# Last feed-forward of a two-layer decoder: the first part's relu outputs are kept in SBUF, and the second part no longer repeats the up-projection

## The edit

In the first part ACT now takes each group out of PSUM with a relu, 128x1024, into `kept`, an SBUF tensor of 128 KB per partition that holds all 32 groups in f32; DVE takes the maxima from there, and it is the relu that frees a PSUM pair. Since `kept` fills SBUF, much else shares places: the scaled, raised and rounded x lie in the last quarter of `kept`, the up-projection's weights and the down-projection's lie in the same place (the latter are fetched in two halves when the last reads of the former are done), and in the second part the raised and the rounded values lie where `xT` was.

- `partition_all_reduce` is gone in both places. `everywhere` multiplies the identity by the column of maxima (DVE, 128x128), PE multiplies that by ones (one f32 matmul), and DVE takes the maximum of the result.
- The scaled copy of x moves from ACT to GpSimd (`tensor_scalar`, 128x1024, eight times).
- In the second part there is no up-projection and no relu. ACT makes two squares of 128x1024 per group, DVE rounds a group with two instructions of 128x1024, PE adds eight matmuls of the down-projection. `kept` is overwritten in place. The order is written out: in blocks n = 1 to 3 `fin` of the block before comes behind the groups k = 1, 2, 4, 5 and `apply` behind k = 2, 4, 5, 6; the last block's four `fin` and `apply` stand behind everything.
- The three semaphores of the norms are now one set for the whole kernel, with counts that run on (`so_far`); the other stages are the same else.

```diff
+        kept = sb("kept", [P, NB, NG, WIDE])
+        weights = sb("weights", [P, 2, NG * KD * P], BF16)
...
+                for h in range(2):
+                    eng.wait_ge(up_full, (NB - 1) * NG + (h + 1) * NG // 2)
+                    eng.dma_start(weights[:, h, :].rearrange("p (c n) -> p c n", c=D // P),
+                                  rows[:, :, h * NG * P:(h + 1) * NG * P]).then_inc(w_loaded[h], 16)
...
-                    if use >= 3:
-                        eng.wait_ge(up_free, use - 2)
+                    if use >= 3:
+                        eng.wait_ge(up_kept, use - 2)
...
+                def spread_top(n, bank):
+                    eng.wait_ge(topped, 3 * n - 1)
+                    eng.matmul(bank, ones[:, :], diag[:, :], start=True, stop=True).then_inc(spread, 1)
...
-                for c in range(B):
-                    scale_x(c)
-                    if c >= 1:
-                        copy_x(c - 1)
-                copy_x(B - 1)
+                raise_x(0)
+                raise_x(1)
+                copy_x(0)
+                copy_x(1)
+                raise_x(2)
+                raise_x(3)
+                for n in range(NB):
+                    for k in range(NG):
+                        use = n * NG + k
+                        eng.wait_ge(up_full, use + 1)
+                        eng.activation(kept[:, n, k, :], pairs[use % 3].rearrange("p j n -> p (j n)"), ACT.Relu).then_inc(up_kept, 1)
+                        if n < NB - 1 and k in (4, 6):
+                            copy_x(2 * n + 2 + (k == 6))
+                        if n < NB - 2 and k in (5, 7):
+                            raise_x(2 * n + 4 + (k == 7))
...
+                def everywhere(n, bank, top, source):
+                    eng.tensor_reduce(amax[:, top:top + 1], source, AX.X, ALU.max).then_inc(topped, 1)
+                    eng.wait_ge(topped, 3 * n - 2)
+                    eng.tensor_scalar(diag[:, :], g.ident[:, :], amax[:, top:top + 1], None, ALU.mult).then_inc(topped, 1)
+                    eng.wait_ge(spread, n)
+                    eng.tensor_reduce(scaled[:, top:top + 1], bank, AX.X, ALU.max).then_inc(topped, 1)
...
-                    eng.wait_ge(up_full, use + 1)
-                    eng.tensor_reduce(hmax[:, use:use + 1], pairs[use % 3].rearrange("p j n -> p (j n)"), AX.X,
-                                      ALU.max).then_inc(up_free, 1)
+                    eng.wait_ge(up_kept, use + 1)
+                    eng.tensor_reduce(hmax[:, use:use + 1], kept[:, n, k, :], AX.X, ALU.max).then_inc(up_max, 1)
...
-                eng.partition_all_reduce(scaled[:, 0:1], amax[:, 0:1], P, RED.max).then_inc(reduced, 1)
...
+                for c in range(B):
+                    if c == 0:
+                        eng.wait_ge(w8.linked, 6)
+                    if c >= 2:
+                        eng.wait_ge(xrounded, c - 1)
+                    eng.tensor_scalar(value[c % 2], x_of(c), w8.inverse[:, 0:1], None, ALU.mult).then_inc(valued, 1)
...
-                    eng.activation(relu[z][:, :], g.R[:, plan.buf("R", b, "up", m), :], ACT.Relu,
-                                   scale=scaled[:, 2:3]).then_inc(relued, 1)
...
-                    eng.activation(value[z][:, :], relu[z][:, :], ACT.Square)
-                    eng.activation(raised[z][:, :], relu[z][:, :], ACT.Square, scale=2.0 ** (UP // 2)).then_inc(squared, 1)
+                    if u >= RING:
+                        wait_rounded(eng, u - RING)
+                    eng.activation(raised[u % RING], group, ACT.Square, scale=raise_root)
+                    eng.activation(group, group, ACT.Square, scale=root).then_inc(squared, 1)
...
+                    eng.wait_ge(squared, u + 1)
+                    eng.scalar_tensor_tensor(group, raise_to, LEAST, group, ALU.max, ALU.subtract).then_inc(linked, 1)
+                    links += 1
+                    if u >= RING:
+                        eng.wait_ge(downed, u - RING + 1)
+                    eng.wait_ge(linked, links)
+                    eng.scalar_tensor_tensor(hidden[u % RING], raise_to, LEAST, group, ALU.max, ALU.subtract).then_inc(rounded_v, 1)
+                    if n and k in FINS:
+                        fin(n - 1, FINS[k])
+                    if n and k in APPLIES:
+                        apply(n - 1, APPLIES[k])
+                for t in range(TILES):
+                    fin(NB - 1, t)
+                    if t:
+                        apply(NB - 1, t - 1)
+                apply(NB - 1, TILES - 1)
```

More of the change, by code:

```diff
@@ L58, in __init__ @@
         self.buffer = {r: {} for r in rings}
-        total = {e: 0 for e in events}
+        total = {e: so_far.get(e, 0) for e in events}
         for b, jobs in self.slots:
@@ L2099, in fp8_ffn_1 @@
     HT = 4 * KD
-    LAG = 3
-    NP = 4
-    NZ = 3
-    def slot(prev, nxt):
-        jobs = []
-        for m in range(HT // 2):
-            jobs.append(("up", 0, m))
-            if m >= LAG:
-                jobs.append(("down", 0, m - LAG))
-            elif prev:
-                jobs.append(("down", -1, HT // 2 + m - LAG))
-            if prev and m in (3, 4):
-                jobs.append(("fin", -1, m - 3))
-            if prev and m in (6, 7):
-                jobs.append(("apply", -1, m - 6))
-        return jobs
-    tail = [("down", 0, m) for m in range(HT // 2 - LAG, HT // 2)]
-    tail += [("fin", 0, 0), ("fin", 0, 1), ("apply", 0, 0), ("apply", 0, 1)]
-    plan = Plan(
-        [], [slot(c > 0, c < B - 1) for c in range(B)], tail,
-        events={"full": {"up": 1}, "relu": {"up": 1}, "square": {"up": 1}, "round": {"up": 1}, "down": {"down": 1},
-                "sum": {"fin": 1}, "link": {"up": 1, "fin": STATISTICS_STEPS, "apply": 1},
-                "stats": {"fin": 1}, "rooting": {"fin": POOL_ROOT_STEPS}, "root": {"fin": 1}},
-        rings={"R": (4, ("up",)), "H": (NP, ("up",)), "Z": (NZ, ("up",))})
+    NG = HT // 2
+    NB = B * S // BANK
+    WIDE = 2 * BANK
+    TILES = BANK // P
+    RING = 4
+    FINS = {1: 0, 2: 1, 4: 2, 5: 3}
+    APPLIES = {2: 0, 4: 1, 5: 2, 6: 3}
     with ExitStack() as mem:
@@ L2152, in _, with x_of @@
+        value = [last[:, i, :] for i in range(2)]
+        raised, rounded = ([last[:, at, :].bitcast(BF16)[:, i * WIDE:(i + 1) * WIDE] for i in range(2)] for at in (2, 3))
+        def x_of(c):
+            return g.x[:, c * QT * D:(c + 1) * QT * D]
+        with nc.Block() as block:
             @block.sync
@@ L2279, in fp8_ffn_1 @@
[L2279 to L2302 removed]
+                eng.memset(ones[:, :], 1.0).then_inc(filled, 1)
@@ new lines, in x_tile, with accumulator, _ @@
+        def x_tile(n, t):
+            return g.x[:, (TILES * n + t) * D:(TILES * n + t + 1) * D]
+        def accumulator(n, t):
+            return (g.S if n % 2 else g.R)[:, t, :]
+        with nc.Block() as block:
+            @block.tensor
+            def _(eng):
+                for u in range(NB * NG):
+                    n, k = divmod(u, NG)
+                    if k == 0 and n >= 2:
+                        eng.wait_ge(summed, TILES * (n - 1))
+                    if u in (0, NG // 2):
+                        eng.wait_ge(w_loaded[u // (NG // 2)], 32)
+                    wait_rounded(eng, u)
+                    h, m = divmod(2 * k, NG)
+                    for t in range(TILES):
@@ new lines, in _, with fin, apply @@
+            @block.vector
+            def _(eng):
+                def fin(n, t):
+                    eng.wait_ge(downed, NG * (n + 1))
+                    eng.scalar_tensor_tensor(x_tile(n, t), accumulator(n, t), scaled[:, 1:2], x_tile(n, t),
+                                             ALU.mult, ALU.add).then_inc(summed, 1)
+                    eng.wait_ge(summed, TILES * n + t + 1)
+                    if n:
+                        eng.wait_ge(applied_v, TILES * (n - 1) + t + 1)
+                    norm_statistics(eng, stats, TILES * n + t, x_tile(n, t), st[t]).then_inc(gathered, 1)
+                def apply(n, t):
+                    eng.wait_ge(rooted, before["root"] + TILES * n + t + 1)
+                    norm_apply(eng, x_tile(n, t), x_tile(n, t), st[t]).then_inc(applied_v, 1)
+                links = 0
+                for u in range(NB * NG):
+                    n, k = divmod(u, NG)
+                    group, raise_to = kept[:, n, k, :], raised[u % RING]
+                    eng.wait_ge(squared, u + 1)
[9 more added lines that the diff above has]
+                        apply(n - 1, APPLIES[k])
+                for t in range(TILES):
+                    fin(NB - 1, t)
+                    if t:
+                        apply(NB - 1, t - 1)
+                apply(NB - 1, TILES - 1)
@@ new lines, in _, with root_of @@
+            @block.gpsimd
+            def _(eng):
+                def root_of(n, t):
+                    done = TILES * n + t
+                    eng.wait_ge(gathered, before["stats"] + done + 1)
```

(9 more changed lines are left out.)

211 lines of the change are left out of this document (71 added, 140 removed).

## The computation

```python
def _fp8_matmul(x2d, w):
    scale_x = jnp.maximum(jnp.max(jnp.abs(x2d)) / FP8_MAX, 1e-06)
    scale_w = jnp.maximum(jnp.max(jnp.abs(w)) / FP8_MAX, 1e-06)
    x8 = (x2d / scale_x).astype(jnp.float8_e4m3fn)
    w8 = (w / scale_w).astype(jnp.float8_e4m3fn)
    out = jnp.matmul(x8.astype(x2d.dtype), w8.astype(x2d.dtype).T)
    return out * (scale_x * scale_w)
h = _fp8_matmul(x2d, w_fc)
h = jnp.square(jax.nn.relu(h))
out = _fp8_matmul(h, w_proj)
...
x = _layernorm(x + _L1_ffn_ref(x, L1_ffn_w_fc, L1_ffn_w_proj), axis=-1)
```

## The kernel as it stood

| what | us |
|---|---|
| median of three executions | 2402.31 |
| span of the profiled execution, first to last instruction | 2393.3 |
| between the two (start and end around the span) | 9.0 |
| PE busy in the span | 2087.9 (87%) |
| DVE busy | 1641.9 (69%) |
| ACT busy | 1221.2 (51%) |
| POOL busy | 751.6 (31%) |
| last feed-forward, from its first instruction (2168.3) to its last (2390.1) | 221.8 |
| of it first part, to 2257.15 | 88.8 |
| of it second part, from 2257.15 | 132.9 |

### Its profile

The page is one execution under the profiler, slowest core; times in us unless marked ns, Lnnn a source line. Parts: engine busy times, 40 slices in busy tenths (PEclk is TensorE's granted clock), DMA queues, the critical chain, the costliest instruction groups (busy, mean ns, idle before and its releaser), DMA issues. The chain is left out here.

```text
span 2393.3 us, 40933 instructions
## 1 busy us (share of the span) xinstructions
PE 2087.9 (87%) x15408; PEld 1781.9 (74%) x15408; DVE 1641.9 (69%) x3731; ACT 1221.2 (51%) x3223; POOL 751.6 (31%) x810
## 2 busy tenths in 40 slices
PE   6999999379899888799978789999999999975897
PEld 5899988267777777577767688889988888962454
DVE  3677777547777776688856655566777676765798
ACT  3656655256766664333433244445555554432397
POOL 1222222376666763344430111111111112220012
PEclk8999999689999998899989899999999999997999
DMA  4111121200000000611110032223324221201001
GB/s 163 54 54 47 48 71 63 77 8 6 5 5 6 6 1 1 229 63 36 36 49 1 2 140 93 85 100 127 118 89 154 89 102 57 77 1 71 1 27 45
DMA packets 50875, 143.95 MB, mean 60 GB/s; under 512 B 4588, under 2 KB 15853, under 8 KB 45688
## 3 DMA queue, kind: packets, MB, share of 16 engines
q1 hardware_dynamic: 50680, 141.34, 16.7%
HBM read 111.95 MB, written 29.36 MB: 59 GB/s over the span
## 5 line engine op out<-in xcount | busy, mean ns | idle before, releaser
L2030 POOL TENSOR_TENSOR x_probs<-x_probs,x_total 128x512 f32<-128x512 f32 x128 | 133.2, 1041 | 588.4 <-DVE x_total L2000 588.2
L1951 ACT ACTIVATE x_probs<-x_probs,x_nmax 128x256 f32<-128x256 f32 x256 | 128.3, 502 | 259.3 <-DVE x_nmax L1990 259.3
L139 DVE TENSOR_TENSOR x_probsT_lo<-banks,x_probsT_hi 128x512 fp32r<-128x512 f32 x256 | 168.0, 682 | 51.8 <-ACT x_probsT_hi L133 51.3
L133 ACT ACTIVATE x_probsT_hi<-banks 128x512 fp32r<-128x512 f32 x256 | 144.9, 603 | 107.8 <-PE banks L1885 83.6
L596 PE MATMUL banks<-x_turned,x_wq_hi 128*128 128x256 f32 x1024 | 185.4, 282 | 9.8 <-DVE x_turned L139 9.8
L596 PE MATMUL banks<-x_probsT_hi,x_V_hi 128*128 128x256 f32 x512 | 151.5, 296 | 33.7 <-DVE x_probsT_lo L139 33.7
L596 PEld LDWEIGHTS banks<-x_turned,x_wq_hi 128*128 128x128 f32 x1024 | 157.0, 189 | 11.0 <-DVE x_turned L139 11.0
L901 POOL TENSOR_TENSOR x_probs<-x_probs,x_total 128x960 f32<-128x960 f32 (+1 forms) x128 | 131.7, 1049 | 92.9 <-DVE x_total L1053 92.9
L588 POOL TENSOR_TENSOR a_probs<-a_probs,a_total 128x512 f32<-128x512 f32 (+1 forms) x64 | 94.9, 1493 | 179.7 <-DVE a_total L558 179.7
L1010 ACT ACTIVATE x_probs<-banks,x_nmax 128x240 f32<-128x240 f32 x256 | 114.8, 467 | 68.6 <-DVE x_nmax L1041 68.6
L596 PE MATMUL banks<-x_probsT_hi,x_V_lo 128*128 128x256 f32 x512 | 147.3, 288 | 0.0
(11 more groups left out here) (450 smaller groups left out, 7146.2 us busy)
## 6 DMA issues: line engine op xcount, KB each, us to landing
x_turned<-x_parked SPq DMA_DIRECT2D x24, 1536.0 KB, 6.6
x_parked<-x_turned SPq DMA_DIRECT2D x8, 1536.0 KB, 5.8
x_raw_q<-in_L_xattn_Wq_dram SPq DMA_DIRECT2D x5, 1024.0 KB, 5.2
x_raw_o<-in_L_xattn_Wo_dram SPq DMA_DIRECT2D x5, 1024.0 KB, 8.4
x_all<-in_x_dram SPq DMA_DIRECT2D x2, 2048.0 KB, 18.0
a_sign_raw<-in_L_ffn_W_g_dram SPq DMA_DIRECT2D x8, 512.0 KB, 3.7
f_parked<-a_sign_turned SPq DMA_DIRECT2D x16, 256.0 KB, 2.4
a_sign_raw<-in_L_ffn_W_u_dram SPq DMA_DIRECT2D x8, 512.0 KB, 3.7
```

Of the source, the lines that this page charges most:

```text
L133: return eng.activation(out, in_, ACT.Copy, scale=scale)
L139: return eng.tensor_tensor(out, in_, high.bitcast(F32), ALU.subtract)
L1951: ins = eng.activation(probs[t][r][:, j, :], probs[t][r][:, j, :], ACT.Exp, bias=nmax[:, t, r, j:j + 1], accum_out=total[:, t, r, j:j + 1])
L2030: eng.tensor_tensor(probs[t][r][:, :, :], probs[t][r][:, :, :], total[:, t, r, :].unsqueeze(2).to_broadcast([P, 2, S]), ALU.mult).then_inc ...
```

## A guess before measuring

PE was taken to bound the first part, DVE to set the second's pace. Terms -9.0 + 1.35 + 6.9 + 2.2 - 1.6 - 19.0 + 5.7 = -13.45 us, leaving 2379.85 of the 2393.3 span; plus 9.0, 2388.9, range 2381 to 2397.

## On the chip

The kernel now needs 0.72% less time.

The changed kernel takes **2383.78 us** (median of 4 runs, 2380.61 to 2388.34), the kernel before 2402.81 (median of 4, 2401.89 to 2404.90). The medians lie 19.0 us apart. The ratio of the runs is put at 0.9928, with a 95% interval of 0.9912 to 0.9945: 17.3 us less, at least 13.2 and at most 21.1. The forecast was 2388.9, between 2381 and 2397, faster.

A forecast was written before the change was run, and what follows sets the result against it.

The forecast's parts named there:

- (b): Start of the first part: scaling x on GpSimd delays the roundings, +1.35 us (from -0.5 to +3.4).
- (a): Start of the stage: the first all-reduce's wait goes, replaced by DVE scaling, a matmul and a maximum; gain 9.0 us.
- The rival that another GpSimd instruction would inherit the start-up: Start of the stage: GpSimd's first instruction, whatever it is, pays the 10 us; time 2397.9, chance 0.06.
- The waiting model: First roundings: when GpSimd and DVE conflict, whoever comes second waits; start after 2.4 us, third scaling adds 1.2.
- (c): First part's loop: PE waits a relu longer, 1.14 us, before each of six turns; +6.9 us (+3 to +12).
- (d): End of the first part: last maximum a relu later, new maximum over partitions, one more column operation; +2.2 us.
- (e): Second part's lead to the first rounding: 2.8 us in place of 4.35; gain 1.6.
- (f): Second part's roundings: pairs of 1024 columns take DVE 2.40 us, 103.4 in all against 122.4; gain 19.0.
- (g): Tail after the last rounding: four tiles left in place of two, 11.9 us against 6.2; cost 5.7.
- The rival of PE's lower clock in the second part: Second part: PE, half busy, drops its clock, groups take 2.9 us; 5.2 more, time 2394.1, chance 0.06.
- The rival that would have made it slower: First part: longer waits lower PE's clock, groups take 2.9 us in place of 1.75; time 2426, chance 0.05.

The follow-up runs named there:

- e5: Changed kernel, but the second maximum over the partitions, ending the first part, is GpSimd's all-reduce again; stretch between the parts 6.72 us against 7.70.
- e6: e5 with a spare GpSimd all-reduce added right behind the last scaling of x; stretch between the parts 6.65 us, against 7.70 in the changed kernel.
- e9: Kernel before the change, but the stage's weight loads are issued behind the first all-reduce; stage 217.93 us against 221.77.
- e10: Changed kernel, but ScalarE scales x of batches 0 and 1, and GpSimd begins batch 2 only after both roundings; stage 205.17 us against 208.02.
- e2: Changed kernel, but the first part's roundings of x stand one group earlier; loop 62.78 us against 71.46, stage 199.55.
- e8: Changed kernel, but ScalarE does the last step of each norm; first to last rounding 97.68 us against 103.16, tail 11.63 against 11.09.
- e3: Changed kernel, but each rounding of the second part is done in two halves of 512 columns; first to last rounding 111.54 us against 103.16.
- e4: Changed kernel, but ScalarE takes over DVE's wait for the down-projection of four groups before; first to last rounding 101.19 us against 103.16.
- e7: Changed kernel, but DVE takes each group's maximum from PSUM, ahead of ScalarE's relu, as before the change; loop 75.42 us against 71.46.

## Afterwards

### Why the prediction was right, and where its terms were off

The sign, the size and the place were right: 13.45 us less forecast, 13.75 in the stage. The medians lie 19.0 apart, and the interval of the ratio reaches from 13.2 to 21.1. The 5.3 by which the medians differ more than the stage lie ahead of it, where the instructions are the same and single executions vary by more than that; the change is not shown to have earned them. They are also why 2383.78 lies 5.1 below the forecast of 2388.9. Two of the prediction's own signs of being wrong did show, scalings longer than 1.9 (2.85) and wide DVE instructions longer than 1.3 (1.94, twice): they bear on (b) alone.

(a) **-9.0, measured -8.76.** The wait went, and its replacement took 1.6 where 1.35 stood. That "the first one pays some 10 us of start-up" was right for its place only: e5, e6 and e9 show 5.7 us from where GpSimd comes to the operation, 4.2 more while the weights load, and none on the path if it comes early. The Trainium skill, GPSIMD Engine Reference, Instruction dispatch, gives about 6 us for the first call of a freshly loaded kernel; 5.7 in e6 and e9 agrees, so the page and the 10.36 were both right, for different surroundings. The rival that another GpSimd instruction would inherit the start-up is out: the first scaling took 2.85.

(b) **+1.35, measured +2.39: the mis-sized term.** "I take 1.2, nearer to the one-input row": a scaling took 2.85, above even the upper bound of 1.89, so neither the fill nor the two-input product was a guide to it. The waiting model was off the other way. The first rounding "starts after 2 x 1.2 = 2.4", it said: it started after one scaling, and what ran beside GpSimd was lengthened, 1.23 to 1.94, rather than held off to its end. With the true 2.85 the text's own formula would have given 3 x 2.85 - 2.25 = +6.3. Two errors met, and a term was missing: ScalarE's copies, no longer behind passes of the next batch, gave 0.59 back (e10), so that GpSimd cost 2.98 and not 2.39. The sum owes some of its fit to luck here. The Trainium skill, SBUF — State Buffer, Who interferes with whom, names such a pair as contending and, beside DVE's 2-port modes, has the later of the two block fully; here the first instruction of each rounding ran at its full 1.23 beside GpSimd and the second lost 0.7.

(c) **+6.9 with the relu of (d): 8.04, measured 7.34.** The mechanism is the one named: the wait grew from 0.35 to 1.40, by 1.05 at six places, and once more at the end, 7 x 1.05 = 7.35. The relu takes 1.02, not 1.14; it reads PSUM, the row used read SBUF. That "nothing lies between that could absorb it" held for this order of work; e2 shows that one group of distance absorbs all of it.

(d), (e) **-0.55, measured -0.37.** The matmul way costs 0.98 more than a started all-reduce at this place (e5); 0.85 was written. The lead was 2.75, forecast 2.8.

(f) **-19.0, measured -19.24.** 103.4 forecast, 103.16 measured, but two small errors cancel: 28 waits of 0.07 (2.0) were missed, and a `fin` with `apply` takes 2.04 (2355.18 - 2353.14 in the trace after) in place of 2.22, twelve times 0.18 = 2.2.

(g) **+5.7, measured +4.89.** The last group took 2.00 with its hand-over, 2.2 forecast; the other four tiles cost 0.6 less than 8.9 + 0.8.

The rival of PE's lower clock in the second part, 0.06, half came true and did not matter. The granted clock was 0.83 in the window shown; eight matmuls took 3.21 at 2353.28, after PE had waited 2.15 for DVE, and 1.90 in the groups around it. And the 0.365 that it took for a matmul at the lower clock was a mix: in the earlier trace rows eight took 0.43 at most and four 0.22 (clock 0.62 in that stretch), and a group wholly at the lower level takes 3.4 us, not 2.9. But the ring of four groups covers it, and the prediction's "0.5 in each of the first eight" did not come: only the last group stands bare, where it cost 0.94 in e8, 0.4 to 0.5 in e2, e3 and e4, and nothing here. The rival that would have made it slower did not come: in the loop the clock was 1.00 behind its start, beside waits of 1.40. But its mechanism is real and was not far off: behind waits of 2.63 in e7 the clock did fall.

### What to carry to other kernels

Read a wait before an operation by when its engine could have come to it, not only by who released it: GpSimd's all-reduce was dear because it stood first in a stage, beside its loads. Moving the loads gave 3.84 of the 8.76 us that the new way gave; at the second place, where GpSimd came early, the all-reduce was 0.98 cheaper than the new way. Whether GpSimd could be brought to the first one earlier was not tried. Where an instruction is put into a chain (the relu ahead of the maximum), look for the next place in the queue that already has slack, here one group earlier: it gave 8.5 us, more than half of the whole change. And when work is removed from an engine that did not set the pace, ask what it did to the one that did: here the engine that set the pace was DVE, and what it gained was wider instructions (8.4), fewer tiles in the stretch (4.4) and the end of its waits for ScalarE (4.5).

### What was not expected of the hardware

- GpSimd's one-input scaling of 128x1024 floats by a column: 2.85 us alone, 3.9 beside DVE's roundings; the two-input product of the same width in an early stage has 1.89.
- Beside it only the second of DVE's two rounding instructions was lengthened, 1.23 to 1.94 or 2.02, in three of three cases. In all three the first began within 0.2 us of a scaling's start, the second 1.1 to 1.3 us behind it, so the place in the pair and the place beside the scaling cannot be told apart; why one is spared stays open.
- A second wait on a DVE instruction that already waits for the one before it: 0.07 us each, with the semaphore up for 4 us or more.
- An all-reduce's start-up on GpSimd, from its configuration to the operation: 5.7 us (e6, e9), 9.9 while 4 MB of weights are loaded (before). It runs without the operand, and so can be hidden (e5).
- PE's granted clock in the loop: 0.58 and 0.64 over the four microseconds behind waits of 2.63 (e7), 1.00 behind waits of 1.81 (e7) and 1.40 (the changed kernel); at the lower level a matmul of 512 columns took 0.43 us in place of 0.22.
